# Another opening for an attention and expert kernel: blank products, second keys early, value weights split later

## The edit

TensorE runs eight products of a zeroed bf16 tile into a bank that is not yet in use, before it waits for the first load. The keys of context 1 come right behind those of context 0, and each later set of keys one step earlier. The value weights are split on ScalarE behind the first exponentials and the first copy of values, not ahead of the loop. The values of context 1 are whole products too. The load of context 1 goes ahead of that of the value weights, the identity behind it.

```diff
-    WHOLE = 1
+    WHOLE = 2
...
+        blank = squares[:, 0, :]
...
             sp.dma_start(nullk[:], a["nullk"]).then_inc(s_wk, 16)
+            ctx_load(1)
+            sp.dma_start(wv[:], a["wv"]).then_inc(s_wv, 16)
             sp.dma_start(ident, a["ident"]).then_inc(s_ident, 16)
-            sp.dma_start(wv[:], a["wv"]).then_inc(s_wv, 16)
             for p in range(2):
                 sp.dma_start(vs[M:M1, p, :], a["nullv"]).then_inc(s_wv, 16)
-            ctx_load(1)
             ctx_load(2)
...
-            steps(NB, [(0, keys), (1, k_turn), (0, values), (1, k_times_v)],
+            pe.wait_ge(s_blank, 1)
+            for _ in range(8):
+                pe.matmul(CKV[:, :], blank[:, 0:P], blank[:, :], start=True, stop=True)
+            keys(0, 0, 0)
+            steps(NB, [(-1, keys), (1, k_turn), (0, values), (1, k_times_v)],
                   {1: query_mean, 2: bias_row, NB: output_mean})
...
             K, CKV = (bank[0], bank[7]), bank[3]
             mean_q, mean_o, bias_o = bank[4], bank[5], bank[6]
+            dve.memset(blank, 0.0).then_inc(s_blank, 1)
...
-            act.wait_ge(s_wv, 48)
-            for k in range(KH):
-                act.activation(wv_hi[:, k, :], wv[:, k, :], ACT.Copy).then_inc(s_wvh, 1)
+
+            def wv_high():
+                act.wait_ge(s_wv, 48)
+                for k in range(KH):
+                    act.activation(wv_hi[:, k, :], wv[:, k, :], ACT.Copy).then_inc(s_wvh, 1)
+
             steps(NB, [(1, keT_copy), (0, k_exp), (0, v_copy)],
-                  {2: sum_query_rows, NB: centre_query_rows})
+                  {0: wv_high, 2: sum_query_rows, NB: centre_query_rows})
```

More of the change, by code:

```diff
@@ L228, in xattn_experts @@
         s_wk = sem("s_wk")
+        s_blank = sem("s_blank")
         s_wv = sem("s_wv")
```

## The program it belongs to

```python
x = x + xattn(layernorm(x), ctx)        # x: (8, 256, 256), ctx: (8, 120, 256)
x = x + experts(layernorm(x))

# xattn, 8 heads of 64, a null key and value in front of each sequence
q = layer_norm(x @ Wq); k, v = split(context @ Wkv)
q = softmax(q, axis=-1) * 8
k = softmax(k, axis=2)                   # over the 121 positions
ctx = einsum('bhnd,bhne->bhde', k, v)
out = layer_norm(einsum('bhnd,bhde->bhne', q, ctx)) @ Wout

# experts: 8, each takes its 256 likeliest of 2048 tokens
hmid = gelu(xe @ fc1.T + b1); ye = hmid @ fc2.T + b2
```

## Baseline

| what | us |
|---|---|
| median of 3 runs | 312.9 (311.88 to 313.88) |
| profiled execution, own time | 313.42 |
| its span | 311.5 |
| TensorE products busy | 255.5 (82%) |
| VectorE busy | 216.6 (70%) |
| ScalarE busy | 208.5 (67%) |
| GpSimd busy | 143.9 (46%) |

### Its profile

One profiled execution on the slowest core, in us unless ns is written; L12 is line 12 of the kernel. 1 busy time (PEld: TensorE's weight loads), 2 busy tenths in 40 slices (PEclk: granted clock), 3 DMA queues, 4 the chain that ended last, 5 costly groups with the idle time before them and its releaser, 6 DMA issues.

```text
span 311.5 us, 5758 instructions
## 1 busy us (share of the span) xinstructions
PE 255.5 (82%) x1842; PEld 231.6 (74%) x1842; DVE 216.6 (70%) x655; ACT 208.5 (67%) x676; POOL 143.9 (46%) x162
## 2 busy tenths in 40 slices
PE   3899998498999999999721112899999999999980
PEld 3689985287879898888611112899999999999980
DVE  0666558669999999987557777334979678786530
ACT  1645665578799898997347720376898798989630
POOL 4420000736767768674429943315342545434322
PEclk9999999879999999999975555599999999999996
DMA  6980170022342443422274461002576686723113
GB/s 201 315 253 29 36 269 0 16 68 71 95 139 92 127 128 102 119 70 85 97 282 145 144 248 47 24 12 45 129 222 193 159 300 135 230 47 36 16 21 34
DMA packets 22866, 37.23 MB, mean 120 GB/s; under 512 B 3506, under 2 KB 19250, under 8 KB 20660
## 3 DMA queue, kind: packets, MB, share of 16 engines
q1 hardware_dynamic: 19764, 32.67, 31.9%
q0 software_dynamic: 3072, 4.20, 8.2%
HBM read 30.56 MB, written 6.29 MB: 118 GB/s over the span
## 4 chain that ended last, share of the span: by engine, by line
PE 54%; DVE 30%; issue 4%; POOL 4%; ACT 3%; DMA 2%; DVEq 0%; SPq 0%; POOLq 0%; ACTq 0%
PE bank L684 5%; PE bank L685 5%; PE bank L686 5%; PE bank L701 5%; PE bank L703 5%; PE bank L702 5%; PE bank L474 5%; DVE w_lo L841 3%; DVE hits L955 3%; DVE nqmax L860 3%; DVE stato L877 3%; DVE zq L855 2%; PE bank L512 2%; DVE os L871 2%; PE bank L638 2%
## 5 line engine op out<-in xcount | busy, mean ns | idle before, releaser
L1181 ACT ACTIVATE zq<-zq,nqmax 128x64 f32<-128x64 f32 x128 | 42.7, 335 | 11.6 <-DVE nqmax L860 11.6
L1375 POOL DMA_INDIRECT out_dram<-ys,idx x16 | 27.8, 1737 | 38.0 <-ACT ys L1280 35.9
L1072 DVE TENSOR_TENSOR hm_lo<-hm,hm_hi 128x512 fp32r<-128x512 f32 x32 | 22.0, 691 | 25.9 <-ACT hm_hi L1271 24.2
L701 PE MATMUL bank<-w_lo,hm_hi 128*128 128x256 f32 x128 | 37.4, 293 | 0.5 <-DVE hm_lo L1072 0.5
L684 PE MATMUL bank<-xeT_lo,w_hi 128*128 128x256 f32 x128 | 37.4, 293 | 0.0
L685 PE MATMUL bank<-xeT_hi,w_hi 128*128 128x256 f32 x128 | 37.3, 291 | 0.0
L686 PE MATMUL bank<-xeT_hi,w_lo 128*128 128x256 f32 x128 | 37.2, 291 | 0.0
L1363 POOL DMA_INDIRECT xe<-xn_rows,idx x16 | 18.7, 1171 | 38.7 <-PE bank L666 15.6
L702 PE MATMUL bank<-w_hi,hm_hi 128*128 128x256 f32 x128 | 36.2, 283 | 0.0
L703 PE MATMUL bank<-w_hi,hm_lo 128*128 128x256 f32 x128 | 36.2, 282 | 0.0
L1263 ACT ACTIVATE hm<-bank,b 128x256 f32<-128x256 f32 x64 | 26.9, 471 | 11.3 <-PE bank L686 10.1
(11 more groups left out here) (197 smaller groups left out, 746.6 us busy)
## 6 DMA issues: line engine op xcount, KB each, us to landing
w<-in_w1T_dram SPq DMA_DIRECT2D x4, 1024.0 KB, 4.9
w<-in_w2T_dram SPq DMA_DIRECT2D x4, 1024.0 KB, 5.3
w_odd<-in_w1T_dram SPq DMA_DIRECT2D x4, 1024.0 KB, 5.0
w_odd<-in_w2T_dram SPq DMA_DIRECT2D x4, 1024.0 KB, 5.6
xT<-in_xT_dram SPq DMA_DIRECT2D x16, 128.0 KB, 2.6
xs<-in_x_dram SPq DMA_DIRECT2D x16, 128.0 KB, 2.4
xr<-in_x_dram SPq DMA_DIRECT2D x16, 128.0 KB, 2.5
out_dram<-x SPq DMA_DIRECT2D x16, 128.0 KB, 1.9
```

The lines of the kernel that those rows point to most:

```text
L701: pe.matmul(Y[s][:, 0:H], hm_hi[:, f, col], w2_lo[:, p, f, :], start=(f == 0), stop=False)
L1072: dve.tensor_tensor(hm_lo[:, 2 * g:2 * g + 2, :], hm[:, 2 * g:2 * g + 2, :], hm_hi[:, 2 * g:2 * g + 2, :].bitcast(F32), ALU.subtract).then ...
L1181: ins = act.activation(part, part, ACT.Exp, bias=nqmax[:, p, h:h + 1], accum_out=qsum[:, p, h:h + 1])
L1375: pool.indirect_dma_start(out_rows, bass.IndirectOffsetOnAxis(ap=idx[:, e, s:s + 1].bitcast(U32), axis=0), ys[:, p, s, :], None, compute_o ...
```

## On the chip

The kernel now needs 1.0% more time.

The changed kernel takes 316.62 us (median of 11 runs, 315.43 to 318.07) against 313.58 us for the kernel before (11 runs, 311.88 to 314.23). The ratio is 1.0104, with a 95% interval of 1.0086 to 1.0123: slower by 3.0 us between the medians, by 3.3 us from the ratio. In the profiled executions the span went from 311.5 to 314.2 us. The loss is made in the first loop. The first query products start at 50.88 us before and at 53.68 us after, 2.80 us later; from there to the end of the span the kernels need 260.6 and 260.5 us.

The account below looks back on a forecast made before the run. The prediction took TensorE, waiting for nothing from 13.12 us on, to set the pace. About 2.7 us ahead, less a 0.9 us wait at the loop's end, gave a net gain of 1.8 us: 311.1 us, range 309.3 to 312.7.

Parts of the forecast that it names:

- The step that failed: First loop, opening to end: TensorE's lead of about 2.7 us, less a 0.9 us wait, leaves a net gain of 1.8 us.
- Blank products let the first keys run at the later speed: Opening: blank work from about 1 to 4.6 us takes 1.8 us off the first keys, ending at 6.6 us.
- TensorE gets 2.7 us ahead: Opening: first transposes 1.2 us earlier, one 1.78 us set of keys already done, whole second values 0.3 us back.
- Moving the split of the value weights costs nothing: Head of ScalarE: it waits for loads until 8.13 us anyway, and only the third values need the split.
- At the end TensorE waits 0.9 us for the last exponentials: Loop end, behind product 5: scaling, maxima and exponentials need some 3.65 us, TensorE has 2.75 us of work left.
- The rest is passed on unchanged: Behind the first loop: the net gain of 1.8 us reaches the query tiles and the experts unchanged.
- The other side: Strongest opposing case: blank products don't help, the weight load lands later, VectorE's waits eat the remaining lead; 313.5 us.

## Review

### Why the prediction was wrong

The prediction said 311.1 us, 1.8 us faster, within 309.3 to 312.7. The kernel became slower, by 3.0 us between the medians and 3.3 us from the ratio (1.0104, interval 1.0086 to 1.0123).

**The main cause.** Moving each set of keys one step earlier brought the keys of contexts 5, 6 and 7 too close behind the issue of their loads. Each of these loads is issued only when the values of the context two before are done, since it goes into that context's buffer, and lands 2.0 us later. Before the change the keys came a step later (load issued at 27.65 us, keys at 33.04 us). After it only one product of keys and values, 0.89 us, stood between these values and the keys. TensorE stood still there three times, for 1.1 to 1.2 us each, and a step took 5.98 us instead of 4.52 us. With the loads released by the keys and the split of the earlier context, the only readers of that buffer, and nothing else changed, the kernel took 312.42 us, ratio 1.0004 to the kernel before. With the keys alone put back into their own step it took 312.23 us, ratio 0.999. The same release in the kernel before gave 313.15 us, ratio 1.0011, so it is no gain by itself.

The Trainium skill, "DMA: Bandwidth & Descriptors", section "Rules for kernel authors", has the general rule: issue a transfer early, compute, and wait for it late. This case agrees: with the computing between issue and wait cut to 0.89 us, 1.1 to 1.2 us of each load of 2.0 us were waited for.

**The step that failed** was the passage from a lead of 2.7 us after the opening to a gain of 1.8 us at the end of the loop. It took only 0.9 us off the lead, for the last exponentials, and had every other step run at the old pace; waits for the loads of contexts 5 to 7 stood in it nowhere, and they and what followed from them came to 4.31 us. It treated TensorE, busy without a break from 13.12 to 46.60 us, as the only limit. A busy engine shows that its inputs came in time for the old order, not by how much. That room was about 3.3 us between the landing of a load and its keys (27.65 us and a median of 2.1 us from issue to landing, against 33.04 us). It was smaller than the 4.5 us by which the keys were moved, and 1.2 us is what it lacked.

Point by point:

- *Blank products let the first keys run at the later speed.* Right. The first sixteen and the next sixteen took 3.83 us together; without the blank products they took 6.37 us, and the kernel 318.04 us (ratio 1.0164, interval 1.0119 to 1.0209, four runs).
- *TensorE gets 2.7 us ahead.* Nearly: 2.44 us when the values of context 3 ended. The load for the first keys landed at 4.98 instead of 4.79 us, and the first thirty-two key products took 3.83 us where 3.6 us was reckoned. Together these are 0.4 us; the first transposes, 0.44 us instead of 0.67 us, gave some of it back.
- *Moving the split of the value weights costs nothing.* Right: with the keys in their own step and all else changed, the ratio was 0.999 (0.9964 to 1.0016).
- *At the end TensorE waits 0.9 us for the last exponentials.* Right: 0.96 us in the chain of waits (0.8 us in the table of waits), with the scaling and the maxima ahead of them as forecast. The three terms given for scaling, maxima and exponentials, 0.86, 1.1 and 1.6 us, add up to 3.56 us and not to the 3.65 us stated; the chain has 3.69 us.
- *The rest is passed on unchanged.* Right for what comes behind the loop: from the first query products to the end, 260.6 us before and 260.5 us after.
- *The other side* was put at 313.5 us, by blank products that don't help, later loads of the weights and VectorE's waits. It looked at the wrong loads. The blank products did help, the first values started directly behind the second keys without a wait for their weights, and VectorE's chain held TensorE for 0.96 us, near the 0.9 us of the forecast.

The sum with the measured terms starts from 2.44 us ahead. Without waits for loads the keys of context 5 could have started at 27.85 us, and with 4.52 us per step the keys of context 7 would have ended at 38.67 us. They ended at 42.98 us, so 4.31 us were lost there: 3.5 us in the three waits, and some 0.26 us in each set of keys behind a wait (2.04 us instead of 1.78 us). The last exponentials cost 0.96 us. That is 2.8 us later, as the start of the query products shows (50.88 to 53.68 us).

A smaller limit lies behind the first. With the loads out of the way the trace had the query products only 0.95 us earlier than the kernel before, where 1.5 us was expected. From one set of keys to the next it took 4.70 us instead of 4.52 us, and over three sets that makes up the difference. They seem paced by transposes, their copy and the exponentials on ScalarE, whose end frees the next early keys; that is read from one trace, and no run shows it.

### What to carry to other kernels

When a stage is moved ahead, list all that it waits for, its loads too, and ask of each what releases it and how long it takes from there: an engine without idle time hides how little room these have. Release a buffer by its last reader; here that was the split and the keys, not the values. A load that starts from the engine's own progress does not eat a lead once; it makes every round that contains it longer when the work beside it is too short to cover it. Here a load of 2.0 us had 0.89 us of work beside it, and a round with it took 5.98 us instead of 4.52 us. Without the blank products the whole loop ran later, the query products by 2.9 us in the trace, and the rounds had the same length, 5.97 us.

### What the runs showed of the hardware

- The granted clock reads 1.00 over the whole opening, 0 to 50 us, in all six profiles. Yet sixteen key products took 3.77 us in their first burst and 1.94 us in the next, and thirty-two took 3.83 us behind 3.6 us of blank products and 6.37 us without them. The reading does not show the slow start; the durations do. The Trainium skill, "TensorE: Matmul & The Clock Gate", section "What's actually happening", says that the default is the lower of the two clocks, 1.2 and 2.4 GHz, and that activity releases the higher one. The durations, 3.77 against 1.94 us, agree with it; the granted clock that these profiles give does not.
- VectorE's two small operations on four columns behind the first maxima took 0.77 and 1.20 us before, while GpSimd subtracted the value weights (8.85 to 11.34 us). With the split moved behind them they took 0.16 us each. The rows of the kernel before:

```profile
9.37 0.76 DVE L777 TENSOR_TENSOR nkmax<-nkmax,nnullk 128x4 f32<-128x4 f32 x1
...
10.17 1.19 DVE L779 TENSOR_TENSOR nulld<-nkmax,nullk 128x4 f32<-128x4 f32 x1
```

  They stand in the chain of waits of the kernel before, ahead of the first exponentials, for which TensorE then waited 0.89 us. The overlap in time is all that the rows show of the cause; no run moved the split alone.
- Each load of a context, 120 KB, took 1.94 to 2.02 us from release to use in the changed kernel, with the DMA queues nearly empty (25 GB/s between 25 and 35 us).
